# Moving the zeroing of a scatter table, computing layer-norm and batch-norm statistics earlier, and skipping two padding tiles in a two-stage graph network

### What is the reference?

```python
# x (6250, 128) nodes; src, dst (100000) with dst sorted; edge_attr (100000, 128), all f32
h = max(layernorm(x), 0)
def sage(h, Wn, Wr, b):                        # mean over the incoming edges of a node
    agg = segment_sum(h[src], dst) / max(degree, 1)
    return agg @ Wn + h @ Wr + b
x = x + sage(relu(sage(h, W1n, W1r, b1)), W2n, W2r, b2)
h = max(layernorm(x), 0)
z = concat([h[src], h[dst], edge_attr]) @ W.T + b          # (100000, 256)
z = (z - mean(z, 0)) * rsqrt(var(z, 0) + 1e-5) * gamma + beta
msg = sigmoid(z[:, :128]) * softplus(z[:, 128:])
out = x + (h + zeros.at[src].add(msg))
```

### What was edited?

- Zeroing of `m_tab`: 112 groups in the first convolution (8 behind each of 14 stores of counts), 180 in the second (4 in each of 45 rounds), none in pass 2. GpSimd's clearing of the accumulator at the start waits for DVE's constants.
- Layer norm: DVE takes `bn_stats` of each tile straight from X (in the second norm chunk by chunk beside the combining of the convolution's result), works out scale and shift in three parts of 21, 14 and 14 tiles; ACT writes H as relu(scale * X + shift), tile by tile. P's matmuls of the first two chunks use a single PSUM place, and begin as the first part is normalized.
- Batch norm: the statistics of the first 193 groups are folded into one entry during the last groups of pass 1, so four entries are aggregated after it. The first eight loads of z in pass 2 no longer wait for the batch norm's constants.
- The two padding tiles are left out of the two convolutions' gathers, the gathers of P and the scatter.

```diff
+    LN_PARTS = [(0, 3), (3, 5), (5, 7)]
+    ONE_BANK = QB + 1
     assert NI * NB == NT and ITER * SL == NG and NG % 4 == 0 and NT == ITER
     USES = (NG - DG) // RP
     assert DG + 2 * END + 2 * PAIRS * CS == NG and CITER % 2 == 0 and IT % HR == 0
     assert (NG - DG) % RP == 0 and 2 * CS % RP == 0 and FINE % 2 == 0 and FT % (2 * GT) == 0
     assert JOBS == PAIRS * MID_SORTS and NT == PAIRS * MID_ROOTS
-    ZG, REST = 3, 16
-    ZFIRST = [3, 3, 3, 3, 2, 2, 2, 2]
+    Z1, ZG, ZN = 8, 4, 45
+    ZEROED = 2 * PAIRS + ZN
+    EARLY = NG - LATE
     assert FIRST % PER == 0 and PER % SD == 0 and MID * RZ >= SCAT + RZ and MID + MIDS < DITER
-    assert FIRST == (NT - 1) * ZG + REST and LAST == sum(ZFIRST) + (MID - 1) * RZ
+    assert SG == 2 * PAIRS * Z1 + ZN * ZG and ZN < NT
...
-            return n * (16 * GT)
+            missed = c + ((part, s) == (2, END - 1)) if row_slot(part, s) == RP - 1 else 0
+            return n * (16 * GT) - missed * MISSED
...
-        def halves(c, n):
-
-            b = 2 + 2 * (c % QB)
+        def halves(c, n, first=False):
+
+            b = 2 if first else 2 + 2 * (c % QB)
             return PS[:, b:b + 2, :].rearrange("p a b -> p (a b)")[:, 0:n * H2].rearrange("p (j f) -> p j f", f=H2)
 
         def p_bank(c):
             j0, j1 = QUADS[c % len(QUADS)]
-            return halves(c, j1 - j0)
+            return halves(c, j1 - j0, c < ONE_BANK)
...
                     store_counts(b * 2 + (1 + h), 1 - h, b * 2 + (1 + h))
+                    zero_rows(b * (2 * Z1) + h * Z1, Z1)
...
-            with sp.Fori(0, NT - 1) as i:
-                sp.wait_ge(srt.ranked, i * 2 + 1)
-                load_base(i * 2 + 1)
-                sp.wait_ge(root.product, i + 1 + NT)
-                load_x(i + 1)
-                sp.wait_ge(srt.ranked, i * 2 + 2)
-                load_base(i * 2 + 2)
-                zero_rows(i * ZG, ZG)
-            zero_rows(FIRST - REST, REST)
+            for i0, i1 in ((0, ZN), (ZN, NT - 1)):
+                with sp.Fori(i0, i1) as i:
+                    sp.wait_ge(srt.ranked, i * 2 + 1)
+                    load_base(i * 2 + 1)
+                    sp.wait_ge(root.product, i + 1 + NT)
+                    load_x(i + 1)
+                    sp.wait_ge(srt.ranked, i * 2 + 2)
+                    load_base(i * 2 + 2)
+                    if i1 == ZN:
+                        zero_rows(i * ZG + 2 * PAIRS * Z1, ZG)
...
-                    sp.wait_ge(ms.dve_step, g + 1)
-                    sp.wait_ge(ms.abs_ready, g + 1)
+                    if not (isinstance(d, int) and d == 0):
+                        sp.wait_ge(ms.dve_step, g + 1)
+                        sp.wait_ge(ms.abs_ready, g + 1)
                     sp.dma_start(zin[:, s, :], square(z_tab, g)).then_inc(ms.z_in[s], 16)
-                if isinstance(d, int) and d == 0:
-                    zero_rows(FIRST + sum(ZFIRST[0:s]), ZFIRST[s], src_i[:].bitcast(F32)[:, 0:GT * MW])
-                elif not isinstance(d, (int, Mid)):
-                    zero_rows(d * RZ + (FIRST + sum(ZFIRST) - RZ + s), 1, src_i[:].bitcast(F32)[:, 0:GT * MW])
                 at = back8(d, s, LAG)
                 if at:
                     refill(*at)
-            sp.wait_ge(ms.pads_zeroed, 1)
...
+            pool.wait_ge(consts, 1)
             nc.gpsimd.memset(AGG, 0.0).then_inc(agg_zeroed, 1)
...
-                    for k in range(GT):
-                        t = g * GT + k
+                    for t in range(g * GT, min((g + 1) * GT, FULL)):
+                        k = t - g * GT
...
-                if g == SCAT:
-                    pool.wait_ge(sg.rows_zeroed, 16 * (NT + MID * RZ))
                 pool.wait_ge(ms.row_ready, g + 3)
-                for k in range(GT):
-                    t = g * GT + k
+                for t in range(g * GT, min((g + 1) * GT, FULL)):
+                    k = t - g * GT
...
-            def squares(turn):
-
-                for i in range(NI):
-                    act.wait_ge(ln_sems.centred, i + 1 + turn * NI)
-                    if i >= 2:
-                        act.wait_ge(ln_sems.squares_used, i - 1 + turn * NI)
-                    nc.scalar.activation(o_s[:, i % 2, :], node_tiles(H, i), ACT.Square).then_inc(ln_sems.squared, 1)
-                act.wait_ge(ln_sems.var, turn + 1)
-                nc.scalar.activation(stat[:, 3, :], stat[:, 2, :], ACT.Sqrt).then_inc(ln_sems.root, 1)
-
-            squares(0)
+            def deviations(turn, b):
+
+                t = slice(LN_PARTS[b][0] * NB, LN_PARTS[b][1] * NB)
+                act.wait_ge(ln_sems.var, turn * len(LN_PARTS) + b + 1)
+                nc.scalar.activation(stat[:, 3, t], stat[:, 2, t], ACT.Sqrt).then_inc(ln_sems.root, 1)
+
+            def normalize(turn, b, ready):
+
+                act.wait_ge(ln_sems.scaled, turn * len(LN_PARTS) + b + 1)
+                for i in range(*LN_PARTS[b]):
+                    for j in range(i * NB, (i + 1) * NB):
+                        ins = nc.scalar.activation(H[:, j, :], X[:, j, :], ACT.Relu, bias=stat[:, 5, j:j + 1],
+                                                   scale=stat[:, 4, j:j + 1])
+                    ins.then_inc(ready, 1)
+
+            for b in range(len(LN_PARTS)):
+                deviations(0, b)
+                normalize(0, b, ln.source)
...
-                else:
-                    squares(1)
...
+            def p_rows(i):
+                for c in range(i * len(QUADS), (i + 1) * len(QUADS)):
+                    j0, j1 = QUADS[c % len(QUADS)]
+                    act.wait_ge(pq.product, c + 1)
+                    if i >= 2 and j0 == 0:
+                        act.wait_ge(pq.p_stored[i % 2], 16 * (i // 2))
+                    nc.scalar.copy(p_s[:, i % 2, j0 * H2:j1 * H2].rearrange("p (j f) -> p j f", f=H2), p_bank(c)
+                                   ).then_inc(pq.p_ready, 1)
+
+            deviations(1, 0)
+            normalize(1, 0, node[1].h_ready)
+            deviations(1, 1)
+            act.wait_ge(sg.rows_zeroed, 16 * ZEROED)
             turned_h(0)
-            for c in range(CP):
-                i, (j0, j1) = c // len(QUADS), QUADS[c % len(QUADS)]
-                if j0 == 0 and i + 1 < NI:
+            p_rows_after = {0: 1, 1: 2}
+            for i in range(NI):
+                if i + 1 < NI:
                     turned_h(i + 1)
-                act.wait_ge(pq.product, c + 1)
-                if i >= 2 and j0 == 0:
-                    act.wait_ge(pq.p_stored[i % 2], 16 * (i // 2))
-                nc.scalar.copy(p_s[:, i % 2, j0 * H2:j1 * H2].rearrange("p (j f) -> p j f", f=H2), p_bank(c)
-                               ).then_inc(pq.p_ready, 1)
+                p_rows(i)
+                if i in p_rows_after:
+                    b = p_rows_after[i]
+                    normalize(1, b, node[1].h_ready)
+                    if b + 1 < len(LN_PARTS):
+                        deviations(1, b + 1)
...
-            def row_sum(i):
-                return v.tensor_reduce(stat[:, 0, i * NB:(i + 1) * NB], X[:, i * NB:(i + 1) * NB, :], AX.X, ALU.add)
-
-            def layer_norm(turn, out_ready):
-
-                step(v.tensor_scalar(stat[:, 1, :], stat[:, 0, :], -1.0 / F, None, ALU.mult))
-                for i in range(NI + 1):
-                    if i < NI:
-                        t = slice(i * NB, (i + 1) * NB)
-                        v.tensor_tensor(H[:, t, :], X[:, t, :], bc(stat[:, 1, t], F), ALU.add).then_inc(ln_sems.centred, 1)
-                    if i >= 1:
-                        dve.wait_ge(ln_sems.squared, i + turn * NI)
-                        v.tensor_reduce(stat[:, 0, (i - 1) * NB:i * NB], as_tiles(o_s[:, (i - 1) % 2, :]), AX.X, ALU.add
-                                        ).then_inc(ln_sems.squares_used, 1)
-                dve.wait_ge(ln_sems.squares_used, NI + turn * NI)
-                v.tensor_scalar(stat[:, 2, :], stat[:, 0, :], 1.0 / F, EPS, ALU.mult, ALU.add).then_inc(ln_sems.var, 1)
-                dve.wait_ge(ln_sems.root, turn + 1)
-                inverse_root(step, stat[:, 2, :], stat[:, 3, :], stat[:, 4, :], stat[:, 5, :])
-                for i in range(NI):
-                    t = slice(i * NB, (i + 1) * NB)
-                    v.scalar_tensor_tensor(H[:, t, :], H[:, t, :], 0.0, bc(stat[:, 4, t], F), ALU.max, ALU.mult
-                                           ).then_inc(out_ready, 1)
-                    yield i
-
-            for i in range(NI):
+            def variance(b):
+
+                t = slice(LN_PARTS[b][0] * NB, LN_PARTS[b][1] * NB)
+                even, odd = tile_stats[:, t, 1:3], tile_stats[:, t, 4:6]
+                v.tensor_tensor(stat[:, 0, t], even[:, :, 0], odd[:, :, 0], ALU.add)
+                v.tensor_tensor(stat[:, 1, t], even[:, :, 0], odd[:, :, 0], ALU.subtract)
+                step(v.tensor_tensor(stat[:, 2, t], even[:, :, 1], odd[:, :, 1], ALU.add))
```

(102 more changed lines are left out.)

### What did one profiled run look like?

One profiled execution on the slowest core, in us unless ns is written; L12 is line 12 of the kernel. 1 busy time (PEld: TensorE's weight loads), 2 busy tenths in 40 slices (PEclk: granted clock), 3 DMA queues, 4 the chain that ended last, 5 costly groups with the idle time before them and its releaser, 6 DMA issues.

```text
span 3659.8 us, 63961 instructions
## 1 busy us (share of the span) xinstructions
PE 2482.8 (68%) x14630; PEld 1700.9 (46%) x14631; DVE 1907.1 (52%) x4039; ACT 1385.8 (38%) x2555; POOL 2505.2 (68%) x2545
## 2 busy tenths in 40 slices
PE   0878988778888876888888899872221223667348
PEld 0656666545555555544444444441111112656248
DVE  7755655465566656533333333344433434878448
ACT  3332322120100003422222222228877877878600
POOL 4777777577777750777777777765777777777730
PEclk9989998878899988999999999995555556988579
DMA  4322232345454442788989888868666565887358
GB/s 117 101 88 86 86 103 86 102 144 163 140 179 163 163 148 77 262 297 284 292 284 295 286 287 288 290 223 312 225 210 208 191 221 207 293 294 271 110 187 264
DMA packets 339781, 734.17 MB, mean 201 GB/s; under 512 B 68377, under 2 KB 132221, under 8 KB 335809
## 3 DMA queue, kind: packets, MB, share of 16 engines
q1 hardware_dynamic: 244049, 489.82, 38.5%
q0 software_dynamic: 93440, 218.82, 20.2%
q10 hardware_dynamic: 2160, 24.09, 1.7%
HBM read 457.27 MB, written 275.20 MB: 200 GB/s over the span
## 4 chain that ended last, share of the span: by engine, by line
POOL 42%; PE 23%; issue 16%; DVE 7%; DMA 6%; ACT 3%; DVEq 2%; POOLq 0%; SPq 0%; ACTq 0%
POOL m_tab L853 17%; POOL H L821 9%; POOL arena L821 9%; POOL Q L821 7%; PE PS L1645 6%; PE PS L1635 5%; PE PS L1828 3%; DMA m_tab<-Q,pos_i 2%; PE PS L1707 2%; DMA Q<-base_tab 1%; PE PS L1812 1%; PE PS L1807 1%; DVEq L1193 1%; DVEq L431 1%; PE PS L1773 1%
## 5 line engine op out<-in xcount | busy, mean ns | idle before, releaser
L821 POOL DMA_INDIRECT Q<-h_tab,src_i x960 | 956.3, 996 | 341.2 <-issue 285.9
L853 POOL DMA_INDIRECT m_tab<-Q,pos_i x784 | 781.5, 997 | 275.5 <-issue 232.0
L1837 PE MATMUL PS<-ident,arena 128*128 128x128 f32 x784 | 193.6, 394 | 638.2 <-DVE arena L1525 446.3
L821 POOL DMA_INDIRECT H<-p_tab,src_i x400 | 382.9, 957 | 237.8 <-issue 119.7
L1645 PE MATMUL PS<-Q 128*128 x2668 | 423.8, 306 | 175.5 <-DVE arena L1185 94.9
L1039 ACT ACTIVATE arena<-PS,LB 128x512 f32<-128x512 f32 x392 | 248.1, 684 | 717.3 <-PE PS L1812 714.5
L1645 PEld LDWEIGHTS PS<-Q 128*128 128x128 f32 x2668 | 360.6, 209 | 259.6 <-issue 255.8
L1837 PEld LDWEIGHTS PS<-ident,arena 128*128 128x128 f32 x784 | 125.6, 197 | 700.0 <-issue 406.5
L821 POOL DMA_INDIRECT arena<-p_tab,src_i x384 | 365.2, 951 | 117.0 <-issue 116.1
L1812 PE MATMUL PS<-arena,WC 128*128 128x512 f32 x784 | 369.1, 593 | 0.0
L1807 PE MATMUL PS<-H,Q 128*128 x1464 | 354.2, 384 | 0.0
(11 more groups left out here) (244 smaller groups left out, 4198.8 us busy)
## 6 DMA issues: line engine op xcount, KB each, us to landing
z_tab<-arena SPq DMA_DIRECT2D x196, 512.0 KB
Q<-z_tab SPq DMA_DIRECT2D x196, 512.0 KB, 7.0
Q<-m_tab SPq DMA_DIRECT2D x234, 264.0 KB, 4.4
arena<-in_edge_t SPq DMA_DIRECT2D x196, 256.0 KB, 3.4
m_tab<-arena SPq DMA_DIRECT2D x48, 792.0 KB
m_tab<-src_i SPq DMA_DIRECT2D x112, 264.0 KB
arena<-dst_tab SPq DMA_DIRECT2D x196, 128.0 KB, 4.3
Q<-h_tab,src_i POOLq DMA_INDIRECT x960
```

The lines of the kernel that those rows point to most:

```text
L821: nc.gpsimd.indirect_dma_start(row(s, k), None, table, bass.IndirectOffsetOnAxis(src_i[:, t:t + 1], 0)).then_inc(landed[s], 16)
L853: nc.gpsimd.indirect_dma_start(m_tab, bass.IndirectOffsetOnAxis(pos_i[:, t:t + 1], 0), mrow[:, s, k, :], None).then_inc(ms.scattered[s], 16)
L1837: ins = turn(PS[:, 2 + q, t * P:(t + 1) * P], msg_t[:, q, t * P:(t + 1) * P], ident[:])
```

### How fast was the old version?

| | before |
|---|---|
| median of 3 runs (lowest to highest) | 3666.85 us (3664.57 to 3667.32) |
| profiled execution: own time, span | 3662.22 us, 3659.8 us |
| busy: POOL, PE, DVE, ACT | 68%, 68%, 52%, 38% |
| chain that ended last, by engine | POOL 42%, PE 23%, issue 16%, DVE 7%, DMA 6%, ACT 3% |
| chain, largest lines | scatter L853 17%; gathers L821 9% + 9% + 7% |

### What was predicted before the run?

Most of the span was taken to follow GpSimd, whose gathers and scatters get no cheaper but start earlier; 9 + 20 + 16 + 8 + 7 - 6 + 4 = 58 us off gave 3609 us, range 3588 to 3632.

### Faster or slower?

Change in run time: -1.3%.

The changed kernel takes 3621.81 us (median of four runs, 3601.51 to 3627.41) against 3667.09 us before: a ratio of 0.9874, 95% interval 0.985 to 0.9898, 45 us less. Measured again, beside three of the experiments, it took 3611.91 us against 3664.85 us: 0.9854, interval 0.9831 to 0.9878, 53 us less. The range of 3588 to 3632 us held it; several terms of the sum did not.

What follows compares the result with a forecast made beforehand.

Steps and rivals of the forecast that it cites:

- the first layer norm: Before the first gather: some 12 us of DVE statistics replace 31 us of passes, some 10 come back; 9 us off.
- the fold: Batch norm after pass 1: of the 10.96 us of aggregation about 10 go, folded beside pass 1's last three groups.
- the z loads: Start of pass 2: the fourth z block is loaded earlier, without zeroing between the loads; 6 us off.
- the padding tiles: Gathers and scatter: two tiles in four streams at 1.29 us are 10 us, of which 8 are counted.
- the zeroing at the second convolution's end: The base_tab load of 12.89 us, behind the zeroing of 16 groups, falls to about 5.5; 7 us off.
- the other two zeroing terms: Four-group rounds and 112 groups zeroed in the first convolution cost 6 us; pass 2 without zeroing gains perhaps 4.
- Second layer norm and P: Convolution's end to last P, 72 us: three of four passes leave DVE's path, P starts before the norm ends; 20 us off.
- The strongest way to the other side: Zeroing crowds first-convolution gathers and second-convolution base_tab loads by 80 us, giving about 3,690 us; chance of slower 0.02.

### Why the prediction held, and which of its terms did not

The kernel got 45 us faster in one comparison and 53 in another, and the forecast was 58 us. The largest single cause is the moved zeroing: with it alone put back the kernel took 3631.5 us, 20 us more than the changed kernel beside it (3611.9) and 14 more than the median of all eight runs of the changed kernel; its stages account for 16. About 13 of them lie at the end of the second convolution. There 16 groups (4.2 MB) used to be zeroed ahead of the last load of a small table that the matrix engine waits for, which then took 12.9 us; with the old zeroing and only this transfer moved behind the load, the stretch from the matrix engine's last transposition of a node tile to the convolution's end fell from 47.6 to 38.1 us, and in the changed kernel it is 34.4. Another 3 us are zeroing transfers that stood between the first loads of z. The rest of the gain is the earlier start of the gathers (8 us), z loads that no longer wait for the constants (8), and little terms.

Term by term the stages give about 43 us: 8 for the first layer norm, 4 for the second, 3 for the fold, 11 for the z loads, 4 for the padding tiles, 13 for the zeroing at the second convolution's end, and nothing that shows for the other two zeroing terms. The forecast had 9, 20, 10, 6, 8, 7, -6 and 4. So the total came nearer than its terms, in part because terms that were too large and too small cancelled.

- First layer norm, forecast 9 us off (12 us of statistics in place of 31 us of passes, and some 10 us back for small operations and the tail of the scalar engine's normalizing): right in size, but the terms behind it were not. Gathers start at 41.3 and not 49.45, in all traces of changed kernels 8.2 to 8.6 us earlier. It is not the tail of the normalizing that stands on the path but all 49 activations, 8.2 + 5.5 + 5.5 us between 15.0 and 37.2 us. H is complete at 37.2 and not 41.6 us, and from there to the first gather it takes 4.1 and not 7.9 us: the stores of H are issued over 20 us now and over 8 before, and land in 3.0 us and not 5.0 (medians). The vector engine also begins at 6.6 and not 10.1 us, and one reason is that GpSimd's clearing at the start was moved, which the prediction did not price; no run separates that part. In the first trace the first convolution took 7.5 us longer, and its end came 0.7 us earlier only; in the six others of changed kernels it came 5.2 to 9.6 us earlier.
- Second layer norm and P, forecast 20 us off: this step failed, by size. The stage went from 76.7 to 72.6 us, 4 us. DVE's passes did leave the path as the prediction said, and P's first matmul started 31.3 us behind the convolution's end and not 49.2, 18 us earlier; but P then took 40.5 us and not 26.6. 49 activations had taken the passes' place. 21 of them take 8.19 us, 0.39 each, which I had taken as about 30 us of ACT work with the copies, well hidden beside the rest; in fact 18.7 us of normalizing stand on the chain (6.1 + 2.0 + 5.4 + 1.2 + 3.9): the first part ahead of P, the second and third between the copies of P that the matrix engine waits for. With only one tile of seven normalized (that part of the computation left out) the stage took 59.0 us: then 18 us would have been saved, near the forecast. The Trainium skill, page "ScalarE: Activation LUTs", section "What ACT_TABLE_LOAD costs", prices an activation at 186 ns plus 0.833 ns a column, about 93 ns more for each pointer operand, with 93 ns of overlap back to back; as an estimate from that page, 128 columns with scale and bias from memory come to 386 ns. By that rule, the trace agrees: 0.39 us.
- Batch norm, forecast 10 us for the fold and 6 for the z loads: the sum was near (first scatter 30.6 and 30.2 us behind the last z, and 44.9 before, so 14 to 15 us off where 16 were forecast), the split wrong. The fold is worth 3.2 to 3.6 us, as the run without it showed. It holds the vector engine until 2439.8 while the last z lies ready at 2439.6, so the statistics of the last three groups end 3.1 us behind that z where before they ended 0.6 us behind it; and the constants wait for GpSimd's clearing of the sums, which the long aggregation had covered. With that clearing started later, the addition ahead of the constants took 0.17 us and not 4.77, and they came 4.4 us earlier. The z loads give 11.1 us, of which 3.0 are the zeroing that no longer stands between them.
- Why the addition waited: started 0.57 us behind a GpSimd memset of 5.32 us, it ended 0.02 us behind the memset's end (2448.15 against 2448.13). The Trainium skill, page "SBUF — State Buffer", section "Who interferes with whom", says that tensor_scalar can enter a 2-port mode in which it and GpSimd exclude each other for a whole instruction, whoever comes first, and that a vector instruction with at most one SBUF input outside those modes does not contend. By that rule, the trace agrees: 4.77 us for the addition, while an aggregation beside such a clearing kept its 10.96 us, and bn_stats of fourteen tiles beside one took 2.80 us, 0.20 each as elsewhere.
- Padding tiles, forecast 8 us in four streams: too much. The two convolutions' ends do not follow the last gathers: in the first trace after the change the last gather of the first convolution went out 7.3 us earlier (676.2, not 683.5), and the convolution ended 0.7 us earlier. Pass 1 got 1.6 us shorter and the scatters, with noise, 1 to 8, of which two tiles at 1.29 us are 2.6: about 4 us in all.
- Zeroing, forecast 7 us gained at the second convolution's end, 6 lost in the first convolution and the longer rounds of the second, and 4 gained in pass 2: the first was 13 and not 7, since the long load did not shrink to an ordinary one on the path but left the path. Before, the last ranking matmul waited 9.7 us for it, with the zeroing put back 10.0, and in the changed kernel and with the transfer behind the load it did not wait. Beside the first convolution some 2 us may show (644.1 to 646.2 us in three traces without zeroing there, 645.8 to 648.5 in four of five with it); pass 2 gave nothing that shows (1013.3 and 1017.9 us with zeroing, 1011.6 to 1015.3 in five traces without).
- The strongest way to the other side, zeroing that crowds the two convolutions by 80 us, did not come; DMA's busy share rose from 0.29 to 0.40 in the first one and its length stayed but for one trace.

What stays open: why the first convolution took 652.7 us in one trace and 644 to 648.5 in all others (a load of gathered rows of 6.5 us instead of 2.6 is 3.9 us of it, but such a load stood in a trace of 646.2 us too), and how much of the difference between 45 and 53 us is more than scatter. The changed kernel's eight runs spread over 26 us.

### What carries over to other kernels?

When work moves from a loaded engine to an idle one, price it there by the instruction and ask which of the idle engine's other work has somebody waiting: 49 short activations between copies that the matrix engine needed gave back most of what the vector engine was spared. A large transfer that nobody waits for still belongs behind the small load that somebody does. The long aggregation had run beside a GpSimd memset without loss; behind the short one, a small addition waited for the same memset. So a shortened chain has to be read anew for what used to hide beneath it.

### What did the runs show of the hardware?

- bn_stats of a tile of 128 columns takes 0.276 us alone and 0.207 us in a row of seven (1.45 us); bn_aggr takes 5.4 us for 193 or 196 entries of six and 0.28 us for four, so the long ones take about 4.7 ns for each element that they read.
- The same 2935 matmuls of the second convolution took from 529.5 to 550.2 us of busy time in eight traces, at granted clocks from 0.88 to 0.86 (1.0 is 2.4 GHz). The stage's length moved with them between kernels with the same zeroing (8.3 us for 10.1, and 12.7 for 16.5). Differences below some 10 us between whole runs of this kernel can't be told, while the stages outside the two convolutions repeat within 1 to 4 us, pass 2 within 6.
- A vector cast of 128 columns at the kernel's start took 6.12 us while GpSimd cleared 6321 elements a partition, and ended 0.08 us behind that clearing, though it had started 0.7 us ahead of it, beside smaller ones; with the large clearing held back it takes 0.81 us, and the vector engine's constants are ready at 4.9 us and not at 10.2.
